# Row maxima of element 3 in passes of 128 rows: bias rows and heads' rows in one contraction

## The chip, the cores and the metric

The kernel runs on the 8 cores of one Trainium2 chip, each on 4 of 32 batch elements, with no traffic between the cores. The metric is device microseconds of the slowest core.

## The reference, cut to what matters

```python
def _L0_tok_ref(inputs, score_proj):            # inputs: 32 x 375 x 64
    scores = jnp.einsum('bnf,fo->bn', inputs, score_proj)
    _, top_idx = jax.lax.top_k(scores, k)         # k = 187 of 375 tokens, in order of their score
    ...                                           # the tokens kept, times sigmoid(score)

def _L0_attn_ref(x, ...):                         # x: layer norm of the kept tokens
    qkv = x @ qkv_w.T + qkv_b                     # 8 heads of 8 channels
    qn = q / norm(q); kn = k / norm(k)
    attn = jnp.einsum('bhld,bhmd->bhlm', qn, kn) * scale
    rel = _rel_coords_log(l)                      # sign * log1p of the distance of two positions
    hid = jax.nn.relu(rel @ mlp1_w.T + mlp1_b)
    bias = (hid @ mlp2_w.T + mlp2_b).T.reshape(h, l, l)   # depends on head and distance alone
    attn = jax.nn.softmax(attn + bias[None], axis=-1)
    out = jnp.einsum('bhlm,bhmd->bhld', attn, v)
    return out @ proj_w.T + proj_b

h = _L0_tok_ref(x, ...)
h = h + _L0_attn_ref(_layernorm(h), ...)
h = h + _L0_ffn_ref(_layernorm(h), ...)           # 8 experts, the best 2 by a router, gelu
```

(`norm` and `_layernorm` are shortened here.)

## The kernel before

Each core takes its 4 elements (`b` = 0 to 3) through the same steps: scores and ranks of the tokens, a gather of the 187 kept ones in two tiles of 94 and 93 rows, layer norm, queries, keys and values, attention over 8 heads, the projection, and then the experts. The engines run written-out sequences of steps of several elements, mixed by hand; semaphores order them between engines, and each engine works strictly in the order of its own sequence.

The softmax takes two products. First `row_max(b, n)`, n = 0 to 7, a step for each half of the queries and each pair of heads, makes the logits with the queries on the partitions in `s1` (two banks, used in turn), and VectorE's `split_max` (L851) takes the row maxima of its 2 x 187 columns into columns 24 of `stack`. Then `queries_less_max` (L1276) turns queries and maxima together, ScalarE copies them to `qT2` (L505), and `logits(b, u)`, u = 0 to 7, makes the logits again, keys on the partitions, with the maximum already taken off; ScalarE's `exps` (L512) reads them from `s2`, and `weigh` (L1312) multiplies with the values.

A `row_max` step is two passes of 374 columns into the same bank: one with the 96 rows of the bias (`flip16` as weights, L1266, `bias_q` moving) and one with the heads' rows (`qT1` as weights, L1268, `kT` moving). `kT` holds, for each of the 4 heads of a group, the keys on that head's own 32 partitions and zeros on the others, so that a contraction over 128 partitions takes one head alone. Queries and keys come to this form in `transpose_heads(b)` (L1246): TensorE turns them into two PSUM banks; ScalarE copies the queries (`queries_turned`, L492) into `qT1`; the keys go to `kT` in four copies of 32 partitions, two of VectorE (`transposed_keys`, L844) and two of ScalarE (`keys_turned`, L500). `row_max(b, 0)` waits for `qT1_out` and `t1_out`, `row_max(b, 1)` for `t1_act`.

Around element 3 TensorE's order is: `logits(1, 6)`, `transpose_heads(3)`, `queries_less_max(2, 0)`, `logits(1, 7)`, `row_max(2, 4)`, `row_max(2, 5)`, `logits(2, 0)`, `weigh(1, 0)`, the rest of element 2's maxima and element 1's `weigh`, `queries_less_max(2, 1)`, `logits(2, 3)`; then `row_max(3, 0)` and `(3, 1)`, `outputs_back(1)` (L1321), `logits(2, 4)`, `row_max(3, 2)`, `logits(2, 5)`, `normed_outputs(1)`, `row_max(3, 3)`, `logits(2, 6)`, `project(1)`, `queries_less_max(3, 0)`, `logits(2, 7)`, `row_max(3, 4)` and `(3, 5)`, `logits(3, 0)`, `weigh(2, 0)`, `row_max(3, 6)`, `logits(3, 1)`, `weigh(2, 1)`, `row_max(3, 7)`, `weigh(2, 2)`, `logits(3, 2)`, `weigh(2, 3)`, `queries_less_max(3, 1)`. VectorE reads the attention's output in `divide` (L859, L861) and adds it in `add_attention` (L868).

SyncE issues the loads at the start, the bias by way of a small DRAM tensor `bias_scratch` (`bias_q` at L286, `bias_k` at L292), then the experts' weights (L293 to L296), and later waits for one output after another and stores it (L306). ScalarE issues two loads at the start (L381, L382).

Of the kernel before, what the change touches and what calls it, by code (L numbers as in the profile page):

```python
# [14 lines left out]
B = B_ALL // CORES  # L15
# [25 lines left out]
POOL_TILES = 7  # L41
NEWTON = 3
GATES = 9
MAXTILES = 2 * max(count for _, count in CHUNKS)


# [25 lines left out]
def normed(c):  # L72

    return sum(4 * tiles(k) + 3 + roots(k) for k in range(c))


def passed(eng, sem, value):
# [11 lines left out]
def audio_tower(nc, x, small, weights, row_params, experts, w1_twice, w2_rows, b2_twice, rel_log, out):  # L89
# [7 lines left out]
    with ctx:  # L97
# [6 lines left out]
        def sem(name):  # L104
# [59 lines left out]
        qT1 = sb("qT1", [128, B, 2, LQ], f16)  # L164
        kT = sb("kT", [128, B, 2, 4, LQ], f16)
        qT2 = sb("qT2", [128, 2, LQ], f16)
        V = sb("V", [HALF, B, 2, H, QW])
        P = sb("P", [HALF, 4, 4, LQ])
        oT = sb("oT", [128, 2, LQ])
# [69 lines left out]
            t2_out s2_ready exp_done pv_done oT_out to_ready on_done onT_ready onT_out pr_ready  # L239
            h_done norm_steps xsT_ready xsT_out lg_ready gates0 gates1 gates2 th_done h_ready  # L240
            gelu_done y_ready y_read y_sum y_out y_last out_done half_ready c_small c_weights c_rows
            m2b_scaled t1_act kT_zero low0_done sooner_done low_done b2_done b2_masked y_sums spare""".split()
        S = {n: sem(n) for n in names}
        (c_rel, c_moe, c_moe2, const_pool, const_dve, ones_done, m1c_done, hid_done, dist_ready, dist_rev,
         dist_fwd, dist_low, ls_min, inv_scale, ones_set, ident16_done, rel_ready, sq_done, ln_log,
# [5 lines left out]
         onT_out, pr_ready, h_done, norm_steps, xsT_ready, xsT_out, lg_ready, gates0, gates1, gates2,  # L251
         th_done, h_ready, gelu_done, y_ready, y_read, y_sum, y_out, y_last, out_done, half_ready,
         c_small, c_weights, c_rows, m2b_scaled, t1_act, kT_zero, low0_done, sooner_done, low_done,
         b2_done, b2_masked, y_sums, spare) = [S[n] for n in names]
        gates = (gates0, gates1, gates2)
        x_loaded = [sem("x_loaded%d" % b) for b in range(B)]

# [5 lines left out]
        @block.sync  # L263
        def _(sp):
            def tokens_in(b):

                sp.dma_start(X[0:TQ, b, :, :].rearrange("p c f -> p (c f)"), x_v[b, 0:TQ, :]).then_inc(x_loaded[b], 16)

            tokens_in(0)
            sp.dma_start(X[TQ:TP, :, :, :].rearrange("p b c f -> p b (c f)"),  # L270
                         x_v[:, TQ:TP, :].rearrange("b p n -> p b n")).then_inc(x_rest, 16)
            for b in range(1, B):
                tokens_in(b)
            sp.dma_start(w_all[:, :], weights).then_inc(c_weights, 16)
            sp.dma_start(rows_p[:, :], row_params.broadcast_to([ROWS, 2 * H + 2 * C])).then_inc(c_rows, 16)
            sp.wait_ge(const_dve, 1)
            sp.wait_ge(dist_rev, 1)
            sp.dma_start(bias_dram[2, :, :], dist16[:, 2, :]).then_inc(q_stored, 16)

            def sheared(part, at, width):  # L280

                return bass.AP(bias_dram.tensor, bias_dram.offset + part * H * RW + at,
                               [[1, ROWS], [RW, H], [1, width]])

            sp.wait_ge(q_stored, 16)
            sp.dma_start(bias_q[:, :, :], sheared(2, 1, WQ)).then_inc(q_loaded, 16)  # L286
            sp.wait_ge(dist_fwd, 2)
            sp.wait_ge(dist_low, 1)
            sp.dma_start(bias_dram[0:2, :, :].rearrange("p h w -> h p w"), dist16[:, 0:2, :]).then_inc(k_stored, 16)
            sp.wait_ge(k_stored, 16)  # L290
            for part in range(2):
                sp.dma_start(bias_k[:, part, :, :], sheared(part, 0, WK)).then_inc(k_loaded, 16)  # L292
            sp.dma_start(experts_p[:, :], experts).then_inc(c_moe, 16)  # L293
            sp.dma_start(w1raw[:, :, :].rearrange("p e h -> p (e h)"), w1_twice).then_inc(c_moe, 16)
            sp.dma_start(b2raw[:, :], b2_twice).then_inc(c_moe, 16)
            sp.dma_start(w2[:, :, :].rearrange("p e d -> p (e d)"), w2_rows).then_inc(c_moe2, 16)  # L296

            for m in range(2 * B):
                b, half = m // 2, m % 2
                rows = (HALF, REST)[half]  # L300

                if m < POOL_TILES:
                    sp.wait_ge(y_out, m + 1)
                else:
                    sp.wait_ge(y_last, m + 1 - POOL_TILES)
                sp.dma_start(out[b, half * HALF:half * HALF + rows, :], yo[0:rows, b, half, :]).then_inc(out_done, 16)  # L306

            sp.wait_ge(out_done, 16 * 2 * B)
# [71 lines left out]
        def _(act):  # L380
# [109 lines left out]
            def queries_turned(b):  # L490
                act.wait_ge(t1_ready, b + 1)
                nc.scalar.activation(qT1[:, b, :, :], t1_view[0], ACT.Copy).then_inc(qT1_out, 1)  # L492

            def keys_turned(b):
                act.wait_ge(t1_ready, b + 1)
                if b >= 2:
                    act.wait_ge(kT_zero, 2)
                for hh in (2, 3):
                    q = slice(QW * hh, QW * hh + QW)
                    nc.scalar.activation(kT[q, b, :, hh, :], t1_view[1][q, :, :], ACT.Copy).then_inc(t1_act, 1)  # L500
# [125 lines left out]
            queries_less_max(2, 0)  # L626
            exps(1, 7)
            queries_turned(3)

            exps(2, 0)  # L630
            keys_turned(3)
            exps(2, 1)
            exps(2, 2)
            attention_out(1)
# [38 lines left out]
        def _(dve):  # L673
# [161 lines left out]
            def transposed_keys(b, hh):  # L835


                dve.wait_ge(t1_ready, b + 1)
                if b == 0 and hh == 0:
                    dve.wait_ge(const_dve, 1)  # L840
                if b == 2 and hh == 0:
                    dve.wait_ge(kT_zero, 2)
                q = slice(QW * hh, QW * hh + QW)
                nc.vector.tensor_copy(kT[q, b, :, hh, :], t1_view[1][q, :, :]).then_inc(t1_out, 1)  # L844

            def split_max(b, n):
                if b == B:
# [253 lines left out]
            split_max(2, 1)  # L1101
            split_max(2, 2)
            split_max(2, 3)
            add_attention(0)
            split_max(2, 4)
            split_max(2, 5)
            for hh in range(2):
                transposed_keys(3, hh)
            split_max(2, 6)
            split_max(2, 7)  # L1110
            bias_rows()
# [66 lines left out]
        def _(pe):  # L1178
# [40 lines left out]
            def queries_keys_values(b):  # L1219

                if b >= 2:
                    pe.wait_ge(t1_out, 4)
                    pe.wait_ge(t1_act, 4)
                    pe.wait_ge(qT1_out, 2)
                pe.wait_ge(xnT_out, group_of(b) + 1)
                for half in range(2):
                    last = mm(qkv_at[b][0:HALF, half * 3 * C:(half + 1) * 3 * C], xnT[:, b, half * HALF:(half + 1) * HALF],  # L1227
                              w_qkv, start=True, stop=True)
                last.then_inc(qkv_ready, 1)

            def transpose_heads(b):

                pe.wait_ge(stack_lo, 2 * b) if b else pe.wait_ge(low0_done, 2)
                pe.wait_ge(stack_hi, 3 * (b + 1))
                pe.wait_ge(sel_out, 3)
                passed(pe, qT1_out, b)
                passed(pe, t1_out, 2 * b)
                passed(pe, t1_act, 2 * b)

                pe.wait_ge(xnT_out, 1)  # L1240
                if b == 2:
                    pe.wait_ge(qkv_out, 4)
                for qk in range(2):
                    for g in range(2):
                        for half in range(2):
                            last = nc.tensor.transpose(t1_view[qk][:, g, half * HALF:(half + 1) * HALF],  # L1246
                                                       stack[:, b, half, qk, 4 * g:4 * g + 4, :].rearrange("p h w -> p (h w)"),
                                                       ident16[0:HALF, 0:HALF])
                last.then_inc(t1_ready, 1)

            def row_max(b, n):

                if b == B:
                    return
                half, j = ORDER[n] // 4, ORDER[n] % 4
                g, hh = j // 2, 2 * (j % 2)
                if n == 0:
                    pe.wait_ge(qT1_out, b + 1)
                    pe.wait_ge(t1_out, 2 * b + 2)
                if n == 1:  # L1260
                    pe.wait_ge(t1_act, 2 * b + 2)

                passed(pe, neg_max, 8 * b + n - 1)
                o = s1[0:HALF, 512 * (n % 2):512 * (n % 2) + 2 * NSEL]
                shear = HALF * (1 - half)
                mm(o.rearrange("p (h m) -> p h m", h=2), flip16[:, :],  # L1266
                   bias_q[:, 2 * j:2 * j + 2, shear:shear + NSEL], start=True, stop=False)
                mm(o.rearrange("p (h m) -> p h m", h=2), qT1[:, b, g, half * HALF:(half + 1) * HALF],  # L1268
                   kT[:, b, g, hh:hh + 2, 0:NSEL], start=False, stop=True).then_inc(s1_ready, 1)
# [11 lines left out]
            def logits(b, u):  # L1281
# [2 lines left out]
                rows = HALF - tile  # L1284
                if u % 4 == 0:
                    pe.wait_ge(t2_out, 2 * b + g + 1)

                passed(pe, exp_done, 8 * b + u - 1)
                at, h0 = 512 * k, 4 * g + 2 * k
# [257 lines left out]
            logits(b, 4)  # L1547
            normed_outputs(b - 1)
            pe.wait_ge(t1_out, 2 * B)
            pe.wait_ge(t1_act, 2 * B)  # L1550
            transpose_normed(0)
            logits(b, 5)
            project(b - 1)
# [5 lines left out]
            pe.wait_ge(low_done, 2)  # L1559
            pe.wait_ge(b2_masked, 2)  # L1560
            pe.wait_ge(t1_out, 2 * B)
            pe.wait_ge(t1_act, 2 * B)
            pe.wait_ge(neg_max, 8 * B)
            route(0)
            logits(b, 7)
# [81 lines left out]
```

## Time and profile before

| | us |
|---|---|
| runs of the kernel | median 102.58 (102.5 to 102.66) |
| the profiled execution | 102.78 |
| its span on the slowest core (core 5) | 101.1 |
| spans of the 8 cores | 99.8 to 101.1 |
| busy: TensorE | 90.8 (90% of the span) |
| busy: VectorE | 77.3 (76%) |
| busy: ScalarE | 58.1 (57%) |
| busy: GpSimd | 22.6 (22%) |
| row maxima's two passes, L1266 and L1268, 32 each | 10.7 and 10.3 |
| VectorE's maxima, L851, 32 | 16.9 |

The granted clock is between 0.988 and 1.000 on all cores. The busy time of TensorE counts each matmul from its start to its modelled end; matmuls overlap, so the pace of a row of them is read from their starts, or from the chain of waits, and not from the mean duration of one (322 ns for a pass of 374 columns that follows another by 162 ns). "Busy" leaves out DMA issues and semaphore instructions; a line such as "SPq" or "ACTq" is an engine's own queue, on which a DMA issue takes time.

### The profile page before, as it was taken

How to read it: one execution, taken by the hardware profiler on the slowest of the kernel's cores; microseconds unless marked ns; L12 is line 12 of the kernel's file. 1: busy time of each engine (PE TensorE's matmuls, PEld its weight loads, DVE VectorE, ACT ScalarE, POOL GpSimd, SP SyncE). 2: the span in 40 equal slices, each digit the busy share in tenths (PEclk: the TensorE clock that was granted, in tenths of full speed). 3: DMA queues.
4: the chain of work that ended last, by engine and by line, in shares of the span. 5: the costliest groups of instructions: out<-in, count | busy, mean ns of one | idle time of the engine just before them, and what ended most of it. 6: DMA issues, size and time to landing. Idle time of an engine off the chain costs nothing.

```text
span 101.1 us, 2534 instructions; the slowest of 8 cores (99.8 to 101.1 us)
## 1 busy us (share of the span) xinstructions
PE 90.8 (90%) x903; PEld 68.6 (68%) x903; DVE 77.3 (76%) x271; ACT 58.1 (57%) x152; POOL 22.6 (22%) x61
## 2 busy tenths in 40 slices
PE   0999999898899599999799999997998999999960
PEld 0685599697886377557585588645846988798840
DVE  5879987999899937784657656878696699998481
ACT  2975443165575856766996656357399655547000
POOL 6570030010040000031040000000000036588880
PEclk9999999999999999999999999999999999999998
DMA  1620264972000000000000000000000000000000
GB/s 44 105 68 0 46 139 128 237 216 82 6 3 0 0 0 6 0 0 3 0 0 6 0 0 0 6 0 0 0 0 6 0 3 9 7 13 19 13 9 19
DMA packets 4514, 3.02 MB, mean 30 GB/s; under 512 B 1251, under 2 KB 4243, under 8 KB 4501
## 3 DMA queue, kind: packets, MB, share of 16 engines
q1 hardware_dynamic: 4351, 2.81, 12.0%
q8 instruction: 7, 0.11, 0.5%
q10 hardware_dynamic: 150, 0.04, 0.3%
q14 instruction: 6, 0.05, 0.2%
HBM read 2.65 MB, written 0.21 MB: 28 GB/s over the span
## 4 chain that ended last, share of the span: by engine, by line
PE 65%; DVE 19%; ACT 7%; issue 4%; POOL 1%; POOLq 0%; ACTq 0%; DVEq 0%
PE s L1292 9%; PE s L1395 7%; PE s L1266 5%; PE s L1384 5%; PE MB L1312 5%; PE s L1296 4%; PE s L1268 4%; PE s L1412 3%; PE s L1361 2%; DVE yo L983 2%; PE s L1227 2%; DVE stack L851 2%; PE s L1187 2%; PE MB L1321 1%; PE MB L1384 1%
## 5 line engine op out<-in xcount | busy, mean ns | idle before, releaser
L851 DVE TENSOR_REDUCE stack<-s 94x2 f16<-94x374 f32 x32 | 16.9, 546 | 8.8 <-PE s L1268 8.5
L512 ACT ACTIVATE P<-s 94x376 f32<-94x376 f32 (+1 forms) x32 | 15.3, 479 | 12.7 <-PE s L1296 10.6
L372 POOL TENSOR_TENSOR yw<-yw 94x256 f32<-94x256 f32 (+2 forms) x21 | 10.6, 503 | 32.7 <-DVE yw L968 31.5
L1292 PE MATMUL s<-bias_k,flip 96*94 96x376 f16 (+1 forms) x64 | 15.7, 325 | 0.1
L1395 PE MATMUL s<-ident 128*128 128x128 f16 (+1 forms) x168 | 13.3, 237 | 2.3 <-POOL ident L318 2.3
L1395 PEld LDWEIGHTS s<-ident 128*128 128x128 f16 (+1 forms) x168 | 11.8, 110 | 3.3 <-POOL ident L318 2.3
L545 ACT ACTIVATE hT<-s,experts_p 128x188 f32<-128x188 f32 x32 | 11.1, 420 | 3.7 <-PE s L1361 3.6
L1266 PE MATMUL s<-bias_q,flip 96*94 96x374 f16 x32 | 10.7, 333 | 1.2 <-ACT kT L500 0.6
L1296 PE MATMUL s<-qT,kT 128*94 128x188 f16 (+1 forms) x64 | 10.4, 243 | 0.0
L1268 PE MATMUL s<-kT,qT 128*94 128x374 f16 x32 | 10.3, 323 | 0.0
L1384 PE MATMUL s<-w,hT 128*94 128x64 f32 x96 | 10.0, 249 | 0.0
L1384 PEld LDWEIGHTS s<-w,hT 128*94 128x94 f32 x96 | 8.8, 162 | 1.4 <-issue 1.1
L1296 PEld LDWEIGHTS s<-qT,kT 128*94 128x94 f16 (+1 forms) x64 | 7.8, 122 | 2.5
L1292 PEld LDWEIGHTS s<-bias_k,flip 96*94 96x94 f16 (+1 forms) x64 | 6.7, 124 | 2.6 <-ACT P L512 0.6
L351 POOL TENSOR_TENSOR stack<-qn,stack 94x128 f16<-94x128 f32 x6 | 2.4, 423 | 26.6 <-ACT stack L479 26.6
L1361 PE MATMUL s<-xsT,w1s 128*128 128x188 f16 x64 | 7.8, 245 | 0.3 <-ACT hT L545 0.3
L1312 PE MATMUL MB<-P,V 93*32 93x188 f32 (+1 forms) x128 | 8.0, 333 | 0.0
L1266 PEld LDWEIGHTS s<-bias_q,flip 96*94 96x94 f16 x32 | 3.9, 121 | 3.7 <-DVE stack L851 1.4
L1361 PEld LDWEIGHTS s<-xsT,w1s 128*128 128x128 f16 x64 | 5.1, 101 | 1.4 <-ACT hT L545 0.7
L730 DVE SCALAR_TENSOR_TENSOR flags<-s,sc,before 125x375 f16<-125x375 f32 x9 | 5.2, 605 | 0.2 <-PE s L1187 0.2
L1312 PEld LDWEIGHTS MB<-P,V 93*32 93x32 f32 (+1 forms) x128 | 2.7, 108 | 2.6 <-issue 1.0
L968 DVE TENSOR_TENSOR yw<-s,wfull 94x512 f32<-94x512 f32 x5 | 3.4, 682 | 1.2 <-PE s L1384 1.2
(188 smaller groups left out, 170.3 us busy)
## 6 DMA issues: line engine op xcount, KB each, us to landing
bias_k<-bias_scratch SPq DMA_DIRECT2D x2, 423.0 KB, 5.2
w1raw<-w_twice_dram SPq DMA_DIRECT2D x1, 512.0 KB
bias_q<-bias_scratch SPq DMA_DIRECT2D x1, 421.5 KB, 4.3
X<-in_x_dram SPq DMA_DIRECT2D x4, 90.0 KB, 3.3
w<-w_rows_dram SPq DMA_DIRECT2D x1, 256.0 KB, 7.7
out_dram<-yo SPq DMA_DIRECT2D x4, 23.5 KB
out_dram<-yo SPq DMA_DIRECT2D x4, 23.2 KB
w_all<-weights_dram SPq DMA_DIRECT2D x1, 65.0 KB
```

What stands on the lines that cost most here:

```text
L372: nc.gpsimd.tensor_tensor(yw[:, m, 0:half, :], yw[:, m, 0:half, :], yw[:, m, half:2 * half, :], ALU.add).then_inc(y_sum, 1)
L512: nc.scalar.activation(P[0:rows, pair, 2 * k:2 * k + 2, :].rearrange("p j l -> p (j l)"), s2[0:rows, 512 * k:512 * k + 2 * LQ], ACT.Exp, s ...
L545: nc.scalar.activation(hT[:, e, 2 * b:2 * b + 2, :].rearrange("p t l -> p (t l)"), layer1[n % 4][:, 0:LQ], ACT.Gelu, bias=b1c[:, e:e + 1], ...
L851: nc.vector.tensor_reduce(stack[:, b, half, 0, 2 * j:2 * j + 2, 24:25], s1[0:HALF, 512 * (n % 2):512 * (n % 2) + 2 * NSEL].rearrange("p (h ...
L1266: mm(o.rearrange("p (h m) -> p h m", h=2), flip16[:, :], bias_q[:, 2 * j:2 * j + 2, shear:shear + NSEL], start=True, stop=False)
L1268: mm(o.rearrange("p (h m) -> p h m", h=2), qT1[:, b, g, half * HALF:(half + 1) * HALF], kT[:, b, g, hh:hh + 2, 0:NSEL], start=False, stop= ...
L1292: mm(s2[0:rows, at:at + 2 * LQ].rearrange("p (h l) -> p h l", h=2), flip16[:, 0:rows], bias_k[:, part, h0:h0 + 2, shear:shear + LQ], start ...
L1296: last = mm(s2[0:rows, at + j * LQ:at + (j + 1) * LQ], kT[:, b, g, 2 * k + j, tile * HALF:tile * HALF + rows], qT2[:, g, :], start=False, ...
L1312: last = mm(MB[QW * hh:QW * hh + QW, g * LQ:(g + 1) * LQ], V[0:rows, b, tile, 4 * g + hh, :], P[0:rows, u, hh, :], start=tile == 0, stop=t ...
L1361: last = mm(layer1[n % 4][:, 0:LQ], w1s[:, e, part, :], xsT[:, 2 * b:2 * b + 2, :].rearrange("p t l -> p (t l)"), start=part == 0, stop=pa ...
L1384: last = mm(o[:, (e - at) * C:(e - at + 1) * C], hT[:, e, m, :], w2[:, e, :], start=False, stop=True, skip_group_check=True)
L1395: mm(bank[:, 0:128], operand[:, :], operand[:, :], start=True, stop=True)
```

## The change

The list `MERGED` holds the elements whose row maxima are made in the new way; it is (3,), so only element 3. For it:

- `row_max(3, n)` is two passes of 187 columns, one for each head of the pair, with nothing accumulated between them. Each contracts over 128 rows at once: rows 0 to 95 are the bias (`flip16` in `row_q`, the bias in `row_k`), rows 96 to 127 the head's queries and keys.
- SyncE fills the bias' rows of `row_k` (four transfers from `bias_scratch`, 96 x 4 pieces of 187 f16 each) and of `row_q` (four transfers, from `flip16`), ahead of the load of `w2`.
- VectorE copies the turned keys of element 3 whole, 128 x 376, into `turned_k` (`turned_keys(3)`, behind `split_max(2, 3)` and ahead of `add_attention(0)`), in place of its two copies of 32 partitions behind `split_max(2, 5)`. ScalarE's two copies `keys_turned(3)` behind `exps(2, 0)` are gone.
- SyncE then moves the keys of each quad of 32 partitions to rows 96 to 127 of `row_k`, written twice, for both halves (four transfers), and the queries of quad 0 to `row_q` (one). ScalarE issues the other three transfers of queries right behind its copy of them (`queries_placed(3)`), ahead of `exps(2, 0)`.
- SyncE moves the keys to `kT` as well, in four transfers, for `logits(3, ...)`.
- `row_max(3, 0)` waits in addition for `rows_filled`, `rows_placed` and `queries_in`; `logits`' successor `weigh` is unchanged, and `logits(3, 0)` waits for `keys_placed`.

```diff
+MERGED = (3,)
+def turned(b):
+    return 2 * sum(k not in MERGED for k in range(b + 1))
...
+        turned_k = sb("turned_k", [128, len(MERGED), 2, LQ], f16)
+        row_k = sb("row_k", [128, 4, 2, 2, LQ], f16)
+        row_q = sb("row_q", [128, 4, 2, LQ], f16)
...
+            for half in range(2):
+                for g in range(2):
+                    sp.dma_start(row_k[0:ROWS, :, half, g, 0:NSEL],
+                                 bass.AP(bias_dram.tensor, bias_dram.offset + (2 * H + 4 * g) * RW + 1 + HALF * (1 - half),
+                                         [[1, ROWS], [RW, 4], [1, NSEL]])).then_inc(rows_filled, 16)
+            sp.wait_ge(const_pool, 10)
+            for hh in range(4):
+                sp.dma_start(row_q[0:ROWS, hh, :, :].rearrange("p g (t l) -> p (g t) l", t=2),
+                             flip16[:, :].rearrange("p (o l) -> p o l", o=1).broadcast_to([ROWS, 4, HALF])).then_inc(rows_filled, 16)
             sp.dma_start(w2[:, :, :].rearrange("p e d -> p (e d)"), w2_rows).then_inc(c_moe2, 16)
+
+            for i, b in enumerate(MERGED):
+                quads = [slice(QW * hh, QW * hh + QW) for hh in range(4)]
+                passed(sp, s1_ready, 16 * i)
+                sp.wait_ge(t1_out, 2 * b + 2)
+                for hh in (2, 3, 0, 1):
+                    if hh == 0:
+                        sp.wait_ge(qT1_out, b + 1)
+                        sp.dma_start(row_q[ROWS:128, 0, :, :], qT1[quads[0], b, :, :]).then_inc(rows_placed, 16)
+                    sp.dma_start(row_k[ROWS:128, hh, :, :, :].rearrange("p t g l -> p t (g l)"),
+                                 turned_k[quads[hh], i, :, :].rearrange("p (o g) l -> p o (g l)", o=1)
+                                 .broadcast_to([QW, 2, 2 * LQ])).then_inc(rows_placed, 16)
+                if b == 3:
+                    sp.wait_ge(kT_zero, 2)
+                for hh in range(4):
+                    sp.dma_start(kT[quads[hh], b, :, hh, :], turned_k[quads[hh], i, :, :]).then_inc(keys_placed, 16)
...
+            def queries_placed(b):
+
+                passed(act, s1_ready, 16 * MERGED.index(b))
+                act.wait_ge(qT1_out, b + 1)
+                for hh in range(1, 4):
+                    act.dma_start(row_q[ROWS:128, hh, :, :],
+                                  qT1[QW * hh:QW * hh + QW, b, :, :]).then_inc(queries_in, 16)
...
             queries_turned(3)
+            queries_placed(3)
 
             exps(2, 0)
-            keys_turned(3)
             exps(2, 1)
...
+            def turned_keys(b):
+
+                dve.wait_ge(t1_ready, b + 1)
+                nc.vector.tensor_copy(turned_k[:, MERGED.index(b), :, :], t1_view[1]).then_inc(t1_out, 2)
...
             split_max(2, 3)
+            turned_keys(3)
             add_attention(0)
             split_max(2, 4)
             split_max(2, 5)
-            for hh in range(2):
-                transposed_keys(3, hh)
...
                 if n == 1:
-                    pe.wait_ge(t1_act, 2 * b + 2)
+                    pe.wait_ge(t1_act, turned(b))
+                if n == 0 and b in MERGED:
+                    pe.wait_ge(rows_filled, 16 * 8)
+                    pe.wait_ge(rows_placed, 16 * 5 * (MERGED.index(b) + 1))
+                    pe.wait_ge(queries_in, 16 * 3 * (MERGED.index(b) + 1))
 
                 passed(pe, neg_max, 8 * b + n - 1)
                 o = s1[0:HALF, 512 * (n % 2):512 * (n % 2) + 2 * NSEL]
+                if b in MERGED:
+                    for i in range(2):
+                        last = mm(o[:, i * NSEL:(i + 1) * NSEL], row_q[:, hh + i, g, half * HALF:(half + 1) * HALF],
+                                  row_k[:, hh + i, half, g, 0:NSEL], start=True, stop=True)
+                    last.then_inc(s1_ready, 1)
+                    return
...
+                if u == 0 and b in MERGED:
+                    pe.wait_ge(keys_placed, 16 * 4 * (MERGED.index(b) + 1))
```

The other waits for `t1_act` on TensorE count with `turned` in the same way.

## Rows read from the trace of the kernel before

**Rows 1.** Busy time by stage: stretch, length, busy of each engine, granted clock, DMA, GB/s

```profile
49.10:58.70 9.60, 9.59 (x97) 6.46 (x98) 5.79 (x13) 7.27 (x19) 1.16 (x4) 1.00 0.01 2
58.70:69.00 10.30, 10.30 (x99) 7.15 (x98) 7.70 (x31) 5.63 (x17) 0.00 (x0) 1.00 0.01 2
```

**Rows 2.** Chain of waits, 58 to 70 us: start, us, what

```profile
58.69 0.16 PE s L1296 x2
58.85 0.16 PE s L1266
...
59.50 0.44 PE MB L1321 x4
...
64.69 0.29 PE s L1266
...
69.34 0.27 DVE rz L859
```

**Rows 3.** Timeline, 52 to 58 us: start, us, instruction, idle before it and its releaser

```profile
52.33 0.33 PE L1246 MATMUL MA<-ident,stack 94*128 94x94 f16 x4
...
53.59 1.00 DVE L851 TENSOR_REDUCE stack<-s 94x2 f16<-94x374 f32 x2 [1.40 <-PE s L1268]
53.70 0.47 ACT L492 ACTIVATE qT<-s 128x376 f16<-128x376 f16 x1
...
54.29 0.53 PE L1312 MATMUL MB<-P,V 94*32 94x188 f32 x8
...
54.88 0.48 ACT L512 ACTIVATE P<-s 94x376 f32<-94x376 f32 x1 [0.70 <-PE MB L1312]
...
55.38 0.98 ACT L500 ACTIVATE kT<-MA 32x376 f16<-32x376 f16 x2
...
57.04 0.16 PEld L1292 LDWEIGHTS s<-bias_k,flip 96*93 96x93 f16 x2 [0.30 <-ACT P L512]
```

**Rows 4.** Timeline, 58 to 63 us: element 3's first row maxima and what follows

```profile
58.69 0.33 PE L1266 MATMUL s<-bias_q,flip 96*94 96x374 f16 x1
...
60.48 0.99 DVE L851 TENSOR_REDUCE stack<-s 94x2 f16<-94x374 f32 x2
...
61.76 0.55 DVE L851 TENSOR_REDUCE stack<-s 94x2 f16<-94x374 f32 x1 [0.29 <-PE s L1268]
...
62.36 0.26 PE L1276 MATMUL s<-ident,stack 94*128 94x94 f16 x2
...
62.68 0.32 ACT L505 ACTIVATE qT<-s 128x188 f16<-128x188 f16 x1
```

**Rows 5.** Timeline, 63 to 77 us

```profile
63.59 0.48 PE L1292 MATMUL s<-bias_k,flip 96*94 96x376 f16 x2
...
66.57 0.55 DVE L851 TENSOR_REDUCE stack<-s 94x2 f16<-94x374 f32 x1 [0.50 <-PE s L1268]
...
71.09 0.35 DVE L1134 COPY xsT<-MA 128x376 f16<-128x376 f16 x1 [0.51 <-PE MA L1345]
```

**Rows 6.** Timeline of ScalarE, 0 to 12 us: its two DMA issues

```profile
0.82 0.53 ACTq L381 DMA_DIRECT2D rel<-rel_log_dram  x1
1.37 0.36 ACTq L382 DMA_DIRECT2D small_p<-small_dram  x1
```

**Rows 7.** Timeline of SyncE, 0 to 34 us: the issues of both `bias_k` loads

```profile
15.46 0.89 SPq L292 DMA_DIRECT2D bias_k<-bias_scratch  x2
```

**Rows 8.** Line L306, the issues of the outputs: ns min/median/max, first and last start

```profile
L306 SPq DMA_DIRECT2D out_dram<-yo x8: 237/246/280, 84.4 to 99.0; - x8
```

**Rows 9.** The page's DMA issues: KB each, median us from issue to landing

```profile
bias_k<-bias_scratch SPq DMA_DIRECT2D x2, 423.0 KB, 5.2
...
X<-in_x_dram SPq DMA_DIRECT2D x4, 90.0 KB, 3.3
...
small_p<-small_dram ACTq DMA_DIRECT2D x1, 38.5 KB, 2.1
```

**Rows 10.** DMA queues, 14 to 36 us: packets, MB, share of the 16 engines

```profile
q1 hardware_dynamic: 2189, 1.76, 31.6%
```

More of the change, by code:

```diff
@@ L241, in audio_tower @@
             gelu_done y_ready y_read y_sum y_out y_last out_done half_ready c_small c_weights c_rows
-            m2b_scaled t1_act kT_zero low0_done sooner_done low_done b2_done b2_masked y_sums spare""".split()
+            m2b_scaled t1_act kT_zero low0_done sooner_done low_done b2_done b2_masked y_sums
+            rows_filled rows_placed keys_placed queries_in spare""".split()
         S = {n: sem(n) for n in names}
@@ L253, in audio_tower @@
          c_small, c_weights, c_rows, m2b_scaled, t1_act, kT_zero, low0_done, sooner_done, low_done,
-         b2_done, b2_masked, y_sums, spare) = [S[n] for n in names]
+         b2_done, b2_masked, y_sums, rows_filled, rows_placed, keys_placed, queries_in, spare) = [S[n] for n in names]
         gates = (gates0, gates1, gates2)
@@ L1222, in queries_keys_values @@
                     pe.wait_ge(t1_out, 4)
-                    pe.wait_ge(t1_act, 4)
+                    pe.wait_ge(t1_act, turned(1))
                     pe.wait_ge(qT1_out, 2)
@@ L1237, in transpose_heads @@
                 passed(pe, t1_out, 2 * b)
-                passed(pe, t1_act, 2 * b)
+                passed(pe, t1_act, turned(b - 1))
                 pe.wait_ge(xnT_out, 1)
@@ L1549, in _ @@
             pe.wait_ge(t1_out, 2 * B)
-            pe.wait_ge(t1_act, 2 * B)
+            pe.wait_ge(t1_act, turned(B - 1))
             transpose_normed(0)
@@ L1561, in _ @@
             pe.wait_ge(t1_out, 2 * B)
-            pe.wait_ge(t1_act, 2 * B)
+            pe.wait_ge(t1_act, turned(B - 1))
             pe.wait_ge(neg_max, 8 * B)
```

## The prediction

> **What bounds the kernel now.** I read the busy time by stage first, then the chain of waits around element 3's row maxima, the timeline of the same stretch, and last the DMA issues and their landings. By stage, TensorE is busy 9.59 of 9.60 us between 49.1 and 58.7 us, and 10.30 of 10.30 us between 58.7 and 69.0 us, the stage that holds all of element 3's row maxima; its granted clock is 1.00 in both, so all of this is at the upper level (2.4 GHz). VectorE has 7.70 and ScalarE 5.63 us of work in those 10.30 us [rows 1]. The chain of waits agrees: from 58.7 to 69.3 us it is TensorE nearly throughout, and then passes to VectorE's L859 [rows 2]. So in the stage of the row maxima, time taken from TensorE's sequence should be time taken from the kernel, until another engine is later than TensorE.
>
> **What is removed from TensorE.** Before, one `row_max` step is a pass of 374 columns with the bias rows and a pass of 374 with the heads' rows. The chain shows four such passes, the first two steps of element 3, from 58.85 to 59.50 us: 0.65 us, 0.162 each [rows 2]. After, a step is two passes of 187 columns, each with 128 rows and a weight load of its own. The nearest row is `logits`' L1296, 128x94 weights and 188 columns, f16, back to back: two in 0.16 us, 0.081 us each [rows 2]. The loads number two a step as before and are of the L1296 kind, which hide at that pace. Eight steps x 2 passes x (0.162 - 0.081) = **1.30 us off TensorE**. The bounds: nothing, if a pass cost 0.162 whatever its length (excluded by the L1296 row), and 1.30 us. Steps 6 and 7 follow `weigh` and begin with 0.29 us in place of 0.16 [rows 2]: that bubble of 0.13 us belongs to the change from `weigh`, so I leave it in. All 16 passes lie ahead of the last split maximum at 66.57 us [rows 5].
>
> `row_max(3, 0)` gets three more waits. If each made a bubble like that one, 3 x 0.13 = 0.39 us would be lost; I take nothing, because TensorE's queue holds earlier matmuls while its sequencer takes the waits, and before, the first pass of element 3 with its three waits follows with no idle time of TensorE in its row [rows 4]. The 0.39 stays in the range.
>
> **The keys and their copies.** The keys stand turned in PSUM at 52.66 us. VectorE then idles: its next work begins at 53.59, after 1.40 us idle [rows 3]. The new `turned_keys(3)` is one copy of 128x376; the same shape from the same bank takes 0.35 us (L1134) [rows 5], so 52.7 to 53.1 us. It stands ahead of `add_attention(0)` (before, done ahead of that idle time), which is held until 53.1 us and ends by 53.4, before the 53.59 at which VectorE's next operand comes; the next user of its result, `weigh(1, 0)`, starts on TensorE at 54.29 [rows 3]. Cost nothing, under 1.40 us of idle time; were it gone, the 0.35 us would stand ahead of VectorE's maxima. The removed pair of VectorE copies gives nothing either, as VectorE isn't the bound there.
>
> ScalarE loses `keys_turned(3)`, 0.98 us from 55.38 to 56.36. TensorE's next use of ScalarE's work is `logits(2, 2)` at 57.04, which waits for `exps(2, 0)`, done at 55.4, so the removal alone buys nothing [rows 3]. ScalarE gains three DMA issues behind its copy of the queries (53.70 to 54.17). An issue on its queue held it 0.53 and 0.36 us at the start [rows 6], and SyncE's small ones took 0.25 [rows 8]. Bounds 3 x 0.25 = 0.74 and 3 x 0.53 = 1.59 us; I take 3 x 0.36 = 1.1, as 0.53 is the queue's first. Then `exps(2, 0)` starts at about 55.3 instead of 54.88 and ends by 55.8 (56.3 by the high bound), and TensorE wants it at 57.04 [rows 3]. Cover 0.7 to 1.2 us: cost nothing. With that cover gone, each further 0.1 us of issue would be 0.1 us of TensorE.
> [...]
>
> **When the rows are placed.** SyncE can issue `row_k` of quads 2 and 3 from 53.1 us. At 54.2 (queries copied) it issues three more: 3 x 0.44 us, the pace of the pair that loads `bias_k` (0.89 us for two) [rows 7], so the last starts at 55.1 us; ScalarE's last starts at 54.9. From issue to landing small transfers took 2.1 us (`small_p`), and four queued token loads 3.3 at the median, the 423 KB loads 5.2 [rows 9]. These are some 48 KB and nearest to `small_p`'s 38.5 KB: they land at about 57.2 us, at 58.4 by the 3.3. `row_max(3, 0)` stood at 58.69 before [rows 4], and nothing ahead of it gets faster. Slack 1.5 us, 0.3 by the slower row: **cost nothing**. By the 5.2 row they land at 60.3, and TensorE would wait 1.6 us; with an empty fabric I don't expect that. The four `kT` transfers follow from 55.5 to 57.3 and are wanted by `logits(3, 0)`, at 63.59 before [rows 5] and 62.6 in the new time; even 5.2 us more would be 62.5.
>
> The eight `rows_filled` transfers go behind `w1raw` on SyncE's queue, so nothing that stands before them waits. They are 3072 short packets; the stretch 14 to 36 us moved 2189 in all, 1.76 MB, with the 16 engines busy for 31.6% of it, that is 7 us' worth [rows 10]. So they take about 10 us and end by about 35 us. They are wanted at 58.69, `w2` behind them only by `route(0)` after that, and SyncE's next output is issued at 84.4 us [rows 8]. Nothing.
>
> **Does the saving stay?** Once TensorE is faster, these come next. (a) `queries_less_max(3, 0)` at 62.36 waits for the fourth split maximum, 61.76 to 62.31 [rows 4]. Four steps have gone ahead of it, so TensorE is there at 61.71. VectorE: `divide(1)` is 0.33 earlier; the pair at 60.48 then runs to 61.15, and the fourth, whose operand comes at 61.11, ends at 61.70. They stay level, with no slack: the tightest joint. (b) `logits(3, 0)` is reached at 62.6, and ScalarE's copy behind (a), at 62.68 for 0.32 us before [rows 4], ends at 62.35. (c) The last split maximum at 66.57 had VectorE idle for 0.50 us before it [rows 5]; VectorE's own work allows it 0.8 us earlier plus that 0.50, which is the 1.1 to 1.2 by which its operand moves. (d) VectorE's L859 at 69.34 is where the chain leaves TensorE [rows 2], and VectorE's work ahead of them follows from the split maxima, so they move with it. Everything later hangs on this chain, and no transfer with a time of its own stands in it. I take 1.30 us for the whole.
>
> **The sum.** Against the profiled execution: 102.78 (span 101.1 and 1.7 around it) - 1.30 = 101.48. It lies 0.20 above the median of the runs, so the forecast is 102.58 - 1.30 = 101.28, about **101.3 us**, 1.3% less.
>
> **The rivals.**
> - *The gain is given back at a joint.* At (a) VectorE has no slack. Were each of its four maxima there 0.15 us later, or were the waits' 0.39 us real too, 0.4 to 0.8 us would go; say half: 102.58 - 0.65 = 101.9. For it: a level joint, and 7.70 us of VectorE's work [rows 1] in a stage that shrinks to 9.0. Against it: joints (b) to (d) have 0.25 us and more. Chance 0.20.
> - *More than the passes.* ScalarE's freed 0.98 us lets exponentials and copies go earlier and closes small bubbles in front of TensorE's loads, such as the 0.30 us ahead of the load at 57.04, put down to an exponential [rows 3]. Two or three bubbles of 0.13 us: 102.58 - 1.3 - 0.4 = 100.9. Against it: TensorE is at 10.30 of 10.30 [rows 1]. Chance 0.10.
> - *The rows come late (the other side).* Place: the wait for `rows_placed` and `queries_in` ahead of `row_max(3, 0)`. If transfers on one queue land one after another, three behind 54.2 us at 2.1 us each land at 60.5, TensorE waits 1.8 us, and the time is 102.58 + 1.8 - 1.3 = 103.1. It decides from a landing after 58.69 + 1.30 = 60.0 us. Against it: the token loads, issued one behind another, show 3.3 us and not a multiple of 2.1 [rows 9]. Chance 0.08.
> - *The change doesn't do what it says*: a pass of 187 columns over mixed rows costs what 374 did, 102.6. L1296 speaks against it [rows 2]. Chance 0.02.
>
> **The numbers.** The forecast has 0.60, with 101.0 to 101.6 as its own range; the rivals have 0.20, 0.10, 0.08 and 0.02. The range 100.8 to 102.3 leaves out the late rows, the pass that doesn't shrink and a little of each tail. Faster by over 2% means below 100.5 us, past the second case: 0.07. Slower by over 2% means above 104.6 us, a landing after 62 us: 0.04. Within 2%: 0.89. These 2% are about what a measurement of this kernel can tell from no change.
>
> **What would show it.** In the profile after: element 3's row maxima as 16 passes at 0.08 us, the first at about 58.7 us with no idle time of TensorE ahead of it; ScalarE's three issues ending by 55.5 us and `logits(2, 2)` still near 57.0; `queries_less_max(3, 0)` near 61.7; L859 near 68.0; a span near 99.8 us. Wrong would be a wait of TensorE for a DMA near 58.7, a VectorE wait at 61.7 larger than 0.1 us, or a pass that takes over 0.1 us.

## The result and the profile after

The changed kernel takes 101.79 us (median; 101.36 to 102.08), the kernel before, beside it, 102.71; the ratio is 0.9909, 95% interval [0.9888, 0.993], so 0.93 us less. The range and the ratio leave out the executions in which one die fell into a slower state, some 3 us longer (two of 11 after, one of 10 before). The forecast was 1.30 us less, 101.3. The measured time lies in the range of 100.8 to 102.3, a little above the middle of it and outside the 101.0 to 101.6 that the forecast had as its own; 0.37 us of the forecast gain is missing.

The profiled execution took 102.05 us with a span of 100.3 us on its slowest core, core 1. Its cores span 98.7 to 100.3 us, at granted clocks of 0.992 to 1.000 that do not order them (core: span, granted clock):

```profile
core 1: 100.3 us, clock 0.997
...
core 3: 99.1 us, clock 0.995
...
core 5: 99.0 us, clock 0.997
```

First the busy time by stage, of core 1, with the columns of [rows 1]:

```profile
49.10:58.70 9.60, 9.19 (x94) 6.06 (x93) 5.42 (x11) 5.73 (x16) 1.16 (x4) 1.00 0.14 32
58.70:69.00 10.30, 10.20 (x106) 7.28 (x104) 8.19 (x33) 6.20 (x17) 0.00 (x0) 1.00 0.05 11
```

TensorE was busy for 9.59 of 9.60 us in the first of these stretches before, and 9.19 now: 0.4 us of idle time is new, and it lies ahead of the row maxima, in a stage of which I had said that nothing would change.

The timeline shows where it is. Core 1, from the turning of element 3's heads on:

```profile
51.94 0.33 PE L1293 MATMUL s<-ident,stack 94*128 94x94 f16 x4
...
52.55 0.35 DVE L892 COPY turned_k<-MA 128x376 f16<-128x376 f16 x1 [0.77 <-PE MA L1293]
...
52.93 1.27 SPq L325 DMA_DIRECT2D row_k<-turned_k  x2
...
53.99 2.68 ACTq L534 DMA_DIRECT2D row_q<-qT  x3
...
54.24 1.79 SPq L324 DMA_DIRECT2D row_q<-qT  x1
...
56.07 1.39 SPq L325 DMA_DIRECT2D row_k<-turned_k  x2
...
56.77 0.85 ACT L555 ACTIVATE P<-s 94x376 f32<-94x376 f32 x2 [2.81 <-PE s L1355]
...
57.30 0.52 PE L1351 MATMUL s<-bias_k,flip 96*93 96x376 f16 x2 [0.41 <-ACT P L555]
...
59.18 0.33 PEld L1318 LDWEIGHTS s<-row_k,row_q 128*94 128x94 f16 x4 [0.27 <-issue]
59.21 0.49 PE L1318 MATMUL s<-row_k,row_q 128*94 128x187 f16 x4
```

ScalarE's three issues (ACTq) hold it for 2.68 us where I had taken 1.1. So `exps(2, 0)` starts at 56.77, `logits(2, 2)` stands still for 0.41 us, and ahead of `row_max(3, 0)` there is a second gap: SyncE's one issue of `row_q` took 1.79 us, its last issue of keys ended at 57.46, and the rows were not there in time. (The profile names no releaser for this second gap; the reading rests on core 7 of the first experiment below, where the same gap is put down to the keys' transfer.)

The same lines of core 5, where none of that happens:

```profile
51.36 0.33 PE L1293 MATMUL s<-ident,stack 94*128 94x94 f16 x4
...
52.35 1.39 SPq L325 DMA_DIRECT2D row_k<-turned_k  x2
...
53.41 1.82 ACTq L534 DMA_DIRECT2D row_q<-qT  x3
...
53.78 0.58 SPq L324 DMA_DIRECT2D row_q<-qT  x1
...
54.40 1.23 SPq L325 DMA_DIRECT2D row_k<-turned_k  x2
...
55.34 0.85 ACT L555 ACTIVATE P<-s 94x376 f32<-94x376 f32 x2 [1.96 <-PE MB L1371]
...
57.90 0.48 PE L1318 MATMUL s<-row_k,row_q 128*94 128x187 f16 x4
```

Here an issue takes 0.6 us on both queues, and TensorE has no idle time in its row.

To set core against core I use one stretch of the chain: from the first transpose of element 3's heads (L1246 before, L1293 after) to the reciprocal of element 2's `divide` (L859, L907). It holds all that the change touches behind the fills, and its length doesn't depend on how long the start of the kernel took. Before, it took 17.18 to 17.20 us on all 8 cores; on core 5 it ends at 69.34 us [rows 2] and starts here:

```profile
52.16 0.33 PE L1246 MATMUL s<-ident,stack 94*128 94x94 f16 x4
```

On core 1 it now ends here:

```profile
68.62 0.25 DVE L907 RECIPROCAL rz<-MB 94x16 f32<-94x16 f32 x1 [0.20 <-PE MB L1380]
```

so 68.62 - 51.94 = 16.68 us; on core 5 it is 15.93. By core, 0 to 7: 16.51, 16.68, 16.64, 16.13, 16.14, 15.93, 15.94, 15.93. Three cores have 1.25 or 1.26 us of gain, two 1.05, and three 0.5 to 0.7.

A core's span is the time at which this stretch starts, the stretch, and 31.7 us behind it; the last is the same within 0.05 us on every core, before and after. The start differs from core to core, from 50.88 to 52.21 us. So what the stretch loses on one core is not all lost in the time, which is that of the slowest core: the cores that start last here, 6 and 7, lose nothing, and core 1, which starts at 51.94 and loses 0.75, becomes the slowest.

What differs between the cores can be read from the DMA queues. Core 1 between 54.0 and 54.2 us, then core 5 between 52.4 and 52.6 us (queue: packets that start there, MB, their time as a share of 16 engines):

```profile
q8 instruction: 1, 0.02, 48.3%
```

```profile
q8 instruction: 1, 0.02, 28.2%
```

This is one 16 KB block of instructions. A share of 48.3% of 16 x 0.2 us is 1.55 us, so on core 1 it comes from about 54.1 to 55.6 us. The two issues that began while it came, SyncE's (54.24) and ScalarE's second (54.60), both ended at 56.03; ScalarE's first, which began at 53.99, just ahead of the block, took its usual 0.58 us. On core 5 the block comes from 52.4 to 53.3 us (28.2% of 3.2 us is 0.90): it falls on SyncE's first pair, which takes 1.39 instead of 1.27 and is wanted by nobody yet.

### The profile page after: what moved, and what is told of

It reads as the page before. It is cut to its first block, busy times and chain, and to the rows that moved or that the text cites. A ratio compares the mean times of both kernels' runs of the same rounds, so it can differ in the third digit from the quotient of the medians.

```text
span 100.3 us, 2553 instructions; the slowest of 8 cores (98.7 to 100.3 us)
## 1 busy us (share of the span) xinstructions
PE 89.6 (89%) x903; PEld 68.0 (68%) x903; DVE 76.2 (76%) x270; ACT 57.0 (57%) x150; POOL 22.6 (23%) x61
## 4 chain that ended last, share of the span: by engine, by line
PE 60%; DVE 20%; ACT 9%; issue 5%; ACTq 3%; POOL 1%; POOLq 0%; DVEq 0%
PE s L1351 8%; PE s L1454 7%; PE s L1443 5%; PE s L1355 4%; PE MB L1371 3%; PE s L1323 3%; ACTq L534 3%; PE s L1420 2%; PE s L1471 2%; DVE yo L1031 2%; PE s L1325 2%; PE s L1274 2%; DVE stack L899 2%; PE s L1234 2%; PE s L1318 2%
## 5 line engine op out<-in xcount | busy, mean ns | idle before, releaser
L1323 PE MATMUL s<-bias_q,flip 96*94 96x374 f16 x24 | 8.0, 333 | 1.2 <-ACT kT L543 0.6
L1325 PE MATMUL s<-kT,qT 128*94 128x374 f16 x24 | 7.7, 323 | 0.0
L1323 PEld LDWEIGHTS s<-bias_q,flip 96*94 96x94 f16 x24 | 2.9, 121 | 3.0 <-DVE stack L899 1.2
L780 DVE TENSOR_SCALAR onehot<-place,rank,gate 125x188 f32<-125x188 f32 x12 | 4.6, 418 | 0.0
```

Of the source, the lines that this page charges most:

```text
L1323: mm(o.rearrange("p (h m) -> p h m", h=2), flip16[:, :], bias_q[:, 2 * j:2 * j + 2, shear:shear + NSEL], start=True, stop=False)
```

## The experiments

Theory A: ScalarE's issues are longer than I took, and SyncE's too, so the exponentials and the rows are late. Theory B: the gain is lost at VectorE's joint or in the waits ahead of `row_max`. All ratios are to the kernel before, run beside the experiment.

**ScalarE issues nothing.** SyncE moves element 2's queries in their place, ahead of all the others, so the kernel takes the maxima of those heads with the wrong queries.

```diff
             queries_turned(3)
-            queries_placed(3)
...
+                sp.wait_ge(qT1_out, b)
+                for hh in range(1, 4):
+                    sp.dma_start(row_q[ROWS:128, hh, :, :],
+                                 qT1[QW * hh:QW * hh + QW, b - 1, :, :]).then_inc(queries_in, 16)
```

> ScalarE issues no transfers; in their place SyncE moves element 2's queries to row_q while it is idle near 48 us (so the maxima of heads 1 to 3 of each group are taken with the wrong queries). Theory A (ScalarE held by its three issues, 1.8 to 2.9 us, makes exps(2, 0) late, and SyncE's issues, stretched while both queues issue, make the rows late): SyncE's three issues behind the queries' copy take 0.6 each, TensorE waits neither for an exponential near 57 nor for rows near 58.7, and from the turning of element 3 to L859's successor (the reciprocal of element 2) it takes 15.9 us on every core, where before it takes 17.14; ratio to before near 0.988. Theory B (the gain is eaten by VectorE's joint or by the waits ahead of row_max): the stretch stays between 16.1 and 16.7 us on the same cores as after the change, ratio 0.991.

0.9891 [0.9861, 0.9921]. No core waits for an exponential any more, but the stretch is 15.93, 16.25, 15.98, 15.94, 15.93, 16.33, 15.93 and 16.49 us, where A had expected 15.9 on every core. So one of the two losses was ScalarE's, as A says. The other is still there on three cores, and it refutes a part of A: SyncE's issue is held although ScalarE issues nothing beside it. Core 7:

```profile
53.58 1.75 SPq L328 DMA_DIRECT2D row_q<-qT  x1
...
55.37 1.23 SPq L329 DMA_DIRECT2D row_k<-turned_k  x2
...
58.34 0.49 PE L1321 MATMUL s<-row_k,row_q 128*94 128x187 f16 x4 [0.39 <-DMA row_k<-turned_k]
```

Here the wait has its name: TensorE, 0.39 us, for the keys' rows.

**GpSimd issues the three transfers of queries.**

```diff
             queries_turned(3)
-            queries_placed(3)
...
+            pool.wait_ge(qT1_out, 4)
+            for hh in range(1, 4):
+                pool.dma_start(row_q[ROWS:128, hh, :, :],
+                               qT1[QW * hh:QW * hh + QW, 3, :, :]).then_inc(queries_in, 16)
```

> The three transfers of queries are issued by GpSimd, idle at that time, in place of ScalarE. Theory A: exps(2, 0) starts near 54.7 us again and the wait of 0.4 to 0.6 us near 57 is gone on all cores; SyncE's issues take 0.6 us each if GpSimd's do not collide with them; if the rows land by 58.5 the stretch is 15.9 us on all cores and the ratio near 0.988. If GpSimd's own issues and landings are slower than 4.5 us in all, TensorE waits for them ahead of row_max(3, 0) instead, by as much as they are late. Theory B: as after the change, 0.991.

0.9914 [0.9889, 0.9939], no better than the change itself. Again no wait for an exponential, and GpSimd's transfers land 2.0 us after their issue, so they are not late. But SyncE's `row_q` is held on six cores (1.16 to 1.69 us), and the stretch is 15.93, 16.39, 16.30, 16.31, 16.38, 16.17, 15.93 and 15.92 us. With ScalarE relieved, SyncE's rows alone cost up to 0.46 us of the stretch. Core 1 has both queues side by side:

```profile
53.57 1.69 SPq L324 DMA_DIRECT2D row_q<-qT  x1
53.59 1.65 POOL L405 DMA_DIRECT2D row_q<-qT  x3 [2.04 <-ACT qT L532]
```

SyncE's one issue takes as long as GpSimd's three together. GpSimd's three take 1.65 or 1.66 us on all eight cores, those where SyncE's is held and those where it isn't: whatever holds SyncE's and ScalarE's issues doesn't hold GpSimd's.

**What the transfers cost without the gain.** Each pass is run twice, so that TensorE streams as much as before the change.

```diff
-                    for i in range(2):
+                    for i in (0, 1, 0, 1):
```

> Each 187-column pass is run twice over (same result), so TensorE streams as many columns as before the change, and all that remains is what the transfers and waits cost. Theory A: 1.30 us more than after the change, the stretch from the turning of element 3 to the reciprocal of element 2 is 17.14 us on cores where the issues do not collide and up to 17.9 on the others; ratio to before 1.000 to 1.006. Rival (the passes' length is not what was gained): under 0.6 us more than after the change, ratio at most 0.997.

1.0065 [1.0036, 1.0095], a hair above the 1.006 expected at most. The stretch is 17.19 us on cores 0 and 2, where no issue is held to harm, and up to 17.79 on core 6. 17.19 - 15.93 = 1.26 us is the price of the eight steps' columns, against my 1.30, and 17.19 is the stretch of the kernel before: the three more waits, the VectorE joint, the copies of keys and the moved issues cost nothing when no issue is held. What is left over, up to 0.6 us on the worst core, is the cost of the transfers, and the 0.65% (0.67 us) in the time is of that size; in the profiled execution the slowest core, core 3, has 17.55 us, 0.36 of it left over.

**The price of one issue.** In the kernel before, SyncE issues single transfers of 752 B a partition while it is idle; later SyncE and ScalarE issue four each at the same time.

```diff
+            sp.dma_start(pb[96:128, 0, :], pa[0:32, 0, :]).then_inc(p1, 16)
+            sp.wait_ge(p1, 16)
...
+            sp.dma_start(pb[:, 2, :], pa[:, 0, :]).then_inc(p1, 16)
...
+            sp.dma_start(probe_dram[0:32, 0, :], pa[0:32, 0, :]).then_inc(p1, 16)
...
+            sp.dma_start(pb[0:32, 3, :], probe_dram[0:32, 0, :]).then_inc(p1, 16)
...
+            sp.wait_ge(gelu_done, E)
+            for i in range(4):
+                sp.dma_start(pb[96:128, 4 + i, :], pa[0:32, i, :]).then_inc(p1, 16)
...
+                        act.wait_ge(gelu_done, E)
+                        for i in range(4):
+                            act.dma_start(pc[96:128, i, :], pa[0:32, i, :]).then_inc(p2, 16)
```

> The kernel before with single transfers of 752 B a partition issued by SyncE while it is idle, one at a time: SBUF to SBUF of 32 partitions to partitions 96 on and within 32 to 63, of 128 partitions, SBUF to DRAM, DRAM to SBUF; and then four SBUF to SBUF transfers of 32 partitions issued by SyncE and by ScalarE at the same time. Theory A: every SBUF to SBUF issue takes about 0.6 us whatever its partitions, one to or from DRAM 0.25 to 0.4; together the two queues take 1.2 us an issue or more on at least one of them. Rival: 0.6 us comes from the target rows 96 on, or the issues do not stretch each other.

SyncE's timeline of core 3, without the outputs. The first four lines are SBUF to SBUF: 32 partitions to partitions 96 on, twice; 32 partitions to the same partitions; all 128 partitions. Then two to DRAM, two from DRAM, and the four beside ScalarE's:

```profile
26.16 0.57 SPq L304 DMA_DIRECT2D pb<-pa  x1
28.41 0.51 SPq L306 DMA_DIRECT2D pb<-pa  x1
30.18 0.51 SPq L308 DMA_DIRECT2D pb<-pa  x1
31.95 0.52 SPq L310 DMA_DIRECT2D pb<-pa  x1
33.92 0.34 SPq L312 DMA_DIRECT2D probe_scratch<-pa  x1
...
36.90 0.30 SPq L316 DMA_DIRECT2D pb<-probe_scratch  x1
...
77.66 2.39 SPq L323 DMA_DIRECT2D pb<-pa  x4
```

and ScalarE's four:

```profile
77.62 2.63 ACTq L695 DMA_DIRECT2D pc<-pa  x4
```

An SBUF to SBUF issue takes 0.51 us, for 32 partitions or 128, and one to or from DRAM 0.30 to 0.34. My rows ([rows 6], [rows 7], [rows 8]) were all of the second kind. The last two lines refute what I expected of both queues at once: 0.60 and 0.66 us an issue, not 1.2. Two queues don't stretch each other. (The kernel's own time, 116.99 us, includes the waits that the probe puts in front of the experts and says nothing here.)

Left is what core 1 and core 5 showed: the block of instructions. Theory C: an issue that begins while a 16 KB block of instructions is fetched doesn't end before the fetch has.

**The fetch moved ahead of the transfers.** Of 44 filler matmuls near 22 us, 30 become 60 of half the width. TensorE's sequence is 60 instructions longer there, and takes about as long.

```diff
-            keep_awake(44)
+            keep_awake(14)
+            for _ in range(60):
+                mm(s2[0:64, 1536:1600], ident16[:, 0:64], ident16[:, 0:64], start=True, stop=True)
```

> 30 of the 44 filler matmuls of 128 columns near 22 us are replaced by 60 of 64 columns, about as long in all: 60 instructions more on TensorE ahead of the stretch and nothing else changed, so the next 16 KB instruction block is fetched some 3 us earlier, ahead of element 3's transfers. Theory C (an issue that starts while a 16 KB instruction block is fetched over the same DMA engines is held until the block has come; else an SBUF to SBUF issue takes 0.6 us and three fit under ScalarE's cover): every issue behind the turning takes 0.6 us, ScalarE's three end in 1.8 us, TensorE waits nowhere between 56 and 59, the stretch from the turning of element 3 to the reciprocal of element 2 is 15.9 us on all 8 cores, and the ratio to before is near 0.988. Rival (the two queues stretch each other, or the time is the transfers' own): the issues still take 1.2 us and more on some cores, the stretch is up to 16.7 us, the ratio stays at 0.991.

0.9881 [0.9864, 0.9898], 1.22 us less than before. Core 5, the slowest at 99.9 us; first the queue of instructions between 50.2 and 50.5 us, then the timeline:

```profile
q8 instruction: 1, 0.02, 23.2%
```

```profile
52.22 0.33 PE L1293 MATMUL s<-ident,stack 94*128 94x94 f16 x4
...
53.20 1.27 SPq L325 DMA_DIRECT2D row_k<-turned_k  x2
...
54.26 1.83 ACTq L534 DMA_DIRECT2D row_q<-qT  x3
...
54.52 0.58 SPq L324 DMA_DIRECT2D row_q<-qT  x1
...
55.14 1.24 SPq L325 DMA_DIRECT2D row_k<-turned_k  x2
...
58.75 0.48 PE L1318 MATMUL s<-row_k,row_q 128*94 128x187 f16 x4
```

The block is now fetched from about 50.2 us for 1.1 us (23.2% of 4.8 us), well ahead. On every core ScalarE's three issues take 1.82 to 1.86 us and SyncE's `row_q` 0.58 or 0.59, and the stretch is 15.92 or 15.93 us on all 8, from a start that is where it was (51.2 to 52.2 us). Nothing of the transfers was changed.

**The changed kernel again, on the same chip.**

> The changed kernel beside the others on the same chip: ratio 0.991 by its first measurement, the stretch from turning to reciprocal 15.9 us on cores where the fetch comes 1 us after the turning and 16.1 to 16.7 where it comes 2.2 us after.

0.9916 [0.9889, 0.9943]. Here the fetch begins some 2.2 to 2.3 us after the turning on all cores, `row_q` is held for 1.48 to 1.76 us on all of them, and the stretch is 16.40 to 16.60 us. Beside it, moving the fetch is worth 0.35% (0.9916 - 0.9881), 0.36 us. In the time this is not clear of noise: the intervals overlap, and two of the changed kernel's executions, at 101.50 and 101.52 us, are as fast as those with the fetch moved (101.43 to 101.61). In the stretch it is clear, 15.92 or 15.93 on all cores against 16.40 to 16.60.

**The fetch moved later.** 20 of the filler matmuls become 10 of twice the width.

```diff
-            keep_awake(44)
+            keep_awake(24)
+            for _ in range(10):
+                mm(s2[:, 1536:1792].rearrange("p (o f) -> p o f", o=2), ident16[:, :],
+                   ident16[:, :].rearrange("p (o f) -> p o f", o=1).broadcast_to([128, 2, 128]), start=True, stop=True)
```

> 20 of the 44 filler matmuls near 22 us are replaced by 10 of 256 columns: 20 instructions fewer on TensorE ahead of the stretch, as long in all, so the fetch comes about 1 us later and falls on the last of ScalarE's three issues and on SyncE's second pair of keys. Theory C: those issues are held until the fetch ends, exps(2, 0) starts and the rows land later than after the change, and the stretch from turning to reciprocal is 16.6 us or more on most cores, against 15.9 to 16.7 after the change; ratio 0.992 to 1.0. Rival (nothing to do with the fetch): the same times as after the change, 0.991.

0.9943 [0.9923, 0.9963]. A miss as a manipulation: on seven cores the fetch began 2.2 to 2.4 us after the turning, hardly later than before, and the stretch is 16.30 to 16.74 us. Only on core 6 did it come later, 2.9 us after the turning, and there it left `row_q` alone and held the pair behind it:

```profile
53.93 2.20 ACTq L534 DMA_DIRECT2D row_q<-qT  x3
54.19 0.60 SPq L324 DMA_DIRECT2D row_q<-qT  x1
...
54.83 1.94 SPq L325 DMA_DIRECT2D row_k<-turned_k  x2
```

That is what theory C says of such a fetch; the loss, 0.05 us, was less than I expected. The kernel's ratio is no test of C.

All seven traces with these transfers, core by core, say the same. Every issue of SyncE or ScalarE that began at least 0.1 us after a block's fetch did, and before its end, ended 0.3 to 0.6 us behind the fetch's end (0.3 to 0.4 wherever the issue was longer than usual). None that had begun at least 0.1 us ahead of the fetch took more than its usual 0.6 us, though the fetch overlapped it.

**The fills alone**, in the kernel before (SyncE waits for them at the end):

```diff
+            for half in range(2):
+                for g in range(2):
+                    sp.dma_start(row_k[0:ROWS, :, half, g, 0:NSEL], ...).then_inc(rows_filled, 16)
+            sp.wait_ge(const_pool, 10)
+            for hh in range(4):
+                sp.dma_start(row_q[0:ROWS, hh, :, :]..., flip16[:, :]...).then_inc(rows_filled, 16)
```

> The kernel before with the eight fill transfers of row_k and row_q alone, which nothing reads (SyncE waits for them at the end). The prediction's step: they cost nothing, ratio 1.000. Rival: they hold up instruction fetches or the loads around 20 to 35 us, ratio 1.002 or more.

1.0000 [0.9987, 1.0013], and a stretch of 17.18 or 17.19 us. They are free.

## Why the prediction was right, and where it missed

- **The passes: right.** 1.30 us forecast for the columns. Against the kernel before, the stretch gives 17.19 - 15.93 = 1.26 us on cores where no held issue does harm; running the passes twice takes the same 1.26 us back. The L1296 row of [rows 2] was the right price for a pass of 187 columns.
- **The step that failed is "The keys and their copies", in its term for ScalarE's three issues: 3 x 0.36 = 1.1 us, with 1.59 as the high bound, all under a cover of 0.7 to 1.2 us.** They took 1.82 us where nothing held them and up to 2.85 (core 2). The mechanism was right (issues under the cover, and what they cost once it is gone); the size was off twice. An issue between SBUF and SBUF takes 0.6 us here, and the rows I took it from move data to or from DRAM. Even so it would have been free: three at 0.61 end within the cover, as moving the fetch shows. The 0.4 to 0.6 us that TensorE lost at `logits(2, 2)` on cores 0 to 2 came from the fetch of instructions, which was in no term.
- **"When the rows are placed": put at nothing, also missed.** SyncE's three issues behind the queries were put at 0.44 each, the last starting at 55.1 us. They take 0.6 each when nothing holds them, which still costs nothing. On core 1 the last starts at about 56.7 and the rows cost 0.26 us behind the other wait. On core 7 without ScalarE's issues they cost 0.56 us by themselves. The 2.1 us from issue to landing was near (2.3 at the median for the keys).
- **The copies and their order: right.** `turned_keys(3)` ran from 52.55 to 52.90 us on core 1, and `add_attention(0)` behind it cost nobody anything. The removal of `keys_turned(3)` bought nothing by itself.
- **The fills: right**, 1.0000.
- **The joints behind: right.** The level joint (a) was named the likeliest place for a loss, and B rested on it. It took nothing: with no issue held, the whole 1.26 us arrives at L907. The three added waits ahead of `row_max(3, 0)` cost nothing either.
- **The rivals.** "Given back at a joint", 101.9 us, has nearly the time that was measured, but not its cause: the loss lies ahead of the first row maximum. "The rows come late" named one of the two places and a mechanism that isn't the one seen; at 0.1 to 0.5 us it eats a part of the gain and doesn't turn its sign. "More than the passes" found nothing. Of the prediction's own signs of being wrong, one came: a wait of TensorE for a DMA ahead of the first row maximum. ScalarE's issues, which were to end by 55.5 us, ended at 56.7 on core 1.
- **The number in the range: in part luck.** No term of the sum holds the fetch. It caught five of the eight cores, and not the two that start last; the range had its width from a level joint and from added waits, which cost nothing.

Of the 1.30 us forecast, 0.37 are missing. 0.04 is the size of the passes. The 0.33 that is left, by subtraction, goes with the two late things, both traced to issues held by a fetch. The version with the fetch moved, 0.9881, has the forecast gain but 0.08 us; it is faster than the kernel before, and against the changed kernel it is shown faster in the stretch, not in the time.

## What to carry to other kernels

Price a DMA issue by a row of the same kind (between which memories), and put it on the engine's own timeline, for it holds that engine like an operation. When a gain differs from core to core although all run the same program, look for something whose time isn't set by the program's order: here, the fetch of the next block of instructions. Where one falls on a chain of small transfers that the critical engine waits for, some instructions more ahead of it can move it. Issues by GpSimd were not held here, so giving an idle GpSimd the whole chain is worth trying; no run did that.

## What the runs showed of the hardware

- An issue of an SBUF to SBUF transfer took 0.51 to 0.57 us on SyncE's queue when alone and 0.6 us in a row; to or from DRAM 0.30 to 0.34. 32 or 128 partitions made no difference.
- SyncE and ScalarE can issue at once at 0.60 and 0.66 us each; neither holds the other up.
- A 16 KB block of TensorE's instructions took 0.9 to 1.6 us to come, and issues of SyncE and ScalarE that began meanwhile ended only when it had (0.4 us behind its end on core 1). Issues already under way for 0.1 us, and GpSimd's three (1.65 us in all, with or without a fetch), were not held. That moving the fetch frees them is shown; which part of the path holds them isn't. That the block is TensorE's is inferred: it moved with TensorE's instructions.
- The changed kernel fetches that block 0.9 to 1.1 us after the turning on some cores and 2.1 to 2.3 us after it on others. Why was not tried.
- By the Trainium skill (DMA: Bandwidth & Descriptors, "Anatomy of one DMA — SWDGE (gpsimd) path") the sequencer's dispatch of a DMA issued by GpSimd is some 50 ns, and most of its fixed 2 us is completion. Here GpSimd's transfers landed 2.0 us after their issue, which agrees; but each issue took GpSimd 0.5 to 0.7 us, and there the measurement decides.
